# A graph layer's adjacency matrix: blocks summed and stored, against cells cleared and added by scatters

### What does this kernel compute?

```python
# x (3125, 256), src and dst (50000,), edge_weight (50000,)
H = x
for i in range(3):                                    # three hops
    msg = H[dst] * edge_weight[:, None]
    Hn = segment_sum(msg, src, num_segments=3125) @ Wn[i].T + bn[i]
    H = Hn + H @ Ws[i].T + bs[i]
    if i != 2:
        H = elu(H)
x = layernorm(x + H)
# then a graph attention layer over the same edges, heads=8, with edge features
alpha = leaky(h[src]·a_src + h[dst]·a_dst + relu(edge_attr @ edge_W.T + edge_b)·h[dst])
out = segment_sum(h[src] * segment_softmax(alpha, dst), dst)
x = layernorm(x + out + bias)
```

### What does the change do?

The adjacency matrix becomes a flat table of cells, in tiles as the hops read them, which 18 DMAs from ScalarE's queue clear. The digit sort runs first, and 70 of the low-digit scatters go out with it. One loop of 49 groups of eight columns then compares all keys (destination and source) within the group, TensorE sums the weights of equal ones over the one-hots so found, and GpSimd adds each sum to its cell by an indirect DMA with `compute_op=ALU.add`; edges that are not the last of their kind go to spare cells. A group's adds wait until those of the group before have landed. The other 322 low-digit scatters go out behind the last add, and neither they nor the destination scatters are held back to TensorE's tiles any more. The products ahead of the hops (weights, x, own terms) move from beside the digit sort to beside the add loop. All of the ranking by pair, the read-back, the one-hots, the merges and the block stores are gone.

```diff
-RANK_STEPS = {(0, 4): 40, (0, 5): 15 + 1 + 4, (0, 6): 12, (1, 0): 20, (1, 1): 20}
+AHEAD = 70
+PER_GROUP = 0
+RANK_STEPS = {(1, 0): 20, (1, 1): 35 + 1 + 4, (1, 2): 30, (1, 3): 22}
...
-        adj = dram("adjacency", [NBK + TRASH, P, SW])
+        adj = dram("adjacency", [CELLS, 1])
...
@@ SyncE @@
-            with sp.Fori(0, STEPS) as t:
...
-                for j in range(U):
-                    sp.wait_ge(s_mrg, t * U + j + 1)
-                    sp.dma_start(adj[bass.ds(to[j], 1), :, :].rearrange("b p c -> p (b c)"),
-                                 merged[:, j, :]).then_inc(s_st[j], 16)
...
+            sp.wait_ge(s_adj, 16 * EC)
...
+                        sp.dma_start(a_t[:, q % NA, 0:width(g)], tile_of(g, w)).then_inc(s_a[q % NA], 16)
@@ GpSimd @@
-            for g in range(GROUPS):
-                pool.wait_ge(s_pos, g + 1)
-                for c in range(g * U, g * U + U):
-                    pool.indirect_dma_start(
-                        out=rows_pair, in_=rec[:, c, :],
-                        out_offset=bass.IndirectOffsetOnAxis(ap=place[:, 0, c:c + 1], axis=0),
-                        in_offset=None).then_inc(s_scat, 16)
...
+            for i in range(AHEAD):
+                by_low(i)
+            pool.wait_ge(s_zero, 1 + 16 * FILLS)
+            for t in range(GROUPS):
+                pool.wait_ge(s_left, 2 * t + 2)
+                pool.wait_ge(s_ptot, t + 1)
+                if t:
+                    pool.wait_ge(s_adj, 16 * U * t)
+                for c in range(t * U, t * U + U):
+                    pool.indirect_dma_start(
+                        out=adj, in_=total[:, c:c + 1],
+                        out_offset=bass.IndirectOffsetOnAxis(ap=place[:, 0, c:c + 1], axis=0),
+                        in_offset=None, compute_op=ALU.add).then_inc(s_adj, 16)
...
+            for i in range(AHEAD + PER_GROUP * GROUPS, EC):
                 by_low(i)
...
-                        if n % BURST == 0:
-                            pool.wait_ge(s_amm, BEATS[DST_FROM + int(n * DST_BEAT)])
@@ TensorE @@
+            def key_rows(t, p, cold):
+                if not cold:
+                    pe.wait_ge(s_dup, U * t - U)
+                pe.wait_ge(s_kst, t + 1)
+                for j in range(U):
+                    i = pe.transpose(pair_rows(p)[:, j * P:(j + 1) * P], kst[:, p, j:j + 1].broadcast_to([P, P]), identf[:, :])
+                i.then_inc(s_row, 1)
+
+            def pair_sums(t, p, cold):
+                pe.wait_ge(s_dup, U * t + U)
...
+                for f in range(U):
+                    for j in range(f + 1):
+                        at = found_at(j) + (f - j) * P
+                        i = pe.matmul(pair_totals(p)[:, 3 * f:3 * f + 3], found[:, p, at:at + P],
+                                      w_parts[:, bass.ds(t * U + j, 1), :].rearrange("p c k -> p (c k)"),
+                                      start=j == 0, stop=j == f, skip_group_check=True)
+                i.then_inc(s_tot, 1)
...
-                    if (k, g, w) in ((0, 5, 14), (0, 6, 12), (1, 1, 0)):
+                    if (k, g, w) in ((1, 1, 21), (1, 2, 0), (1, 3, 14)):
                         next(side)
@@ ScalarE @@
+            act.wait_ge(s_zero, 1)
+            for i in range(FILLS):
+                act.dma_start(adj[i * P * FILL:(i + 1) * P * FILL, :].rearrange("(p c) o -> p (c o)", p=P),
+                              zeros[:, :]).then_inc(s_zero, 16)
@@ VectorE @@
+            def find_pairs(t, p, cold, last=False):
...
+                for j in range(U):
+                    n = (U - j) * P
+                    v.scalar_tensor_tensor(out=found[:, p, found_at(j):found_at(j) + n], in0=pair_rows(p)[:, j * P:U * P],
+                                           scalar=key_f[:, bass.ds(t * U + j, 1)], in1=not_before[:, 0:n], op0=ALU.is_equal,
+                                           op1=ALU.mult, accum_out=left[:, p, j:j + 1]).then_inc(s_dup, 1)
...
+            def take_totals(t, p):
+                dve.wait_ge(s_tot, t + 1)
+                v.tensor_reduce(total[:, bass.ds(t * U, U)], pair_totals(p).rearrange("p (c k) -> p c k", k=3), X,
+                                ALU.add).then_inc(s_ptot, 1)
```

More of the change, by code:

```diff
@@ L39 @@
 HI = 32
[L40 to L54, removed]
-RANK_STEPS = {(0, 4): 40, (0, 5): 15 + 1 + 4, (0, 6): 12, (1, 0): 20, (1, 1): 20}
-STARTS_AT, WORDS_AT = 16, 36
-PIECE = 56
-PAD_STEP = 18
+UP = 2 * U
+RUNG = 12
+LOW = 512
+LOW_BITS = 9
+TAILW = 64
+AHEAD = 70
+PER_GROUP = 0
+RANK_STEPS = {(1, 0): 20, (1, 1): 35 + 1 + 4, (1, 2): 30, (1, 3): 22}
+STARTS_AT, WORDS_AT = 34, 50
+PAD_STEP = 7
 FINAL = [(0, 9, 9), (9, 18, 18), (18, USED, 21)]
@@ L75 @@
 OWN_GROUPS = 4
-OWN_BANKS = (4, 5, 1, 3)
 GW = GC // P
@@ L87 @@
 ROWS_STORED = 2 * (NG - 1)
-BEATS = [n * USED + w + 1 for n in range(HOPS * NG) for w in range(USED) if n % NG < NG - 1 or w % 4 == 0]
-assert (P - 1) * PAD_STEP + NS <= N
+WIDE = PADN * GC
+TAIL0 = (NG - 1) * WIDE
+SPARE0 = TAIL0 + PADN * TAILW + 4 * TAILW
+CELLS = 10038528
+FILLS = 18
+FILL = CELLS // (P * FILLS)
+FOUND = U * (U + 1) // 2 * P
+assert GC == LOW and TAIL <= TAILW and SPARE0 + P * U <= CELLS and P * FILLS * FILL == CELLS and CELLS < 1 << 24
+assert GROUPS % 2 == 1 and PADN * (PADN + 1) + PADN < 1 << 24
+assert (P - 1) * PAD_STEP + NCD <= N
 assert USED <= 1 << WBITS and 4 * WBITS <= 24
@@ L173, in build @@
         sort = ExitStack()
[L174 to L180, removed]
+        pads = sb("pads", [P, NCD * REC], F32, sort)
+        order_i = sb("order_i", [P, EC], I32, sort)
         pad_i = sb("pad_i", [P, EC], I32, sort)
-        order_i = sb("order_i", [P, EC], I32, sort)
@@ L194, in build @@
[L194 to L217, removed]
+        zeros = sb("zeros", [P, FILL], F32, sort)
         sort.close()
@@ L224, in build @@
         work = ExitStack()
[L225 to L238, removed]
+        src_i = sb("src_i", [P, EC], I32, work)
+        dst_i = sb("dst_i", [P, EC], I32, work)
+        w_in = sb("w_in", [P, EC], F32, work)
+        cut_i = sb("cut_i", [P, EC], I32, work)
+        group_i = sb("group_i", [P, EC], I32, work)
+        iota_i = sb("iota_i", [P, NC], I32, work)
+        lane_i = sb("lane_i", [P, 1], I32, work)
+        spare_i = sb("spare_i", [P, U], I32, work)
+        tri = sb("tri", [P, P], F32, work)
+        triu = sb("triu", [P, P], F32, work)
+        x_in = sb("x_in", [P, USED, D], F32, work)
+        wraw = sb("wraw", [P, 2, D], F32, work)
+        a_cols = sb("a_cols", [P, 2, 2], F32, work)
+        b_cols = sb("b_cols", [P, 2, HOPS, 2], F32, work)
+        headmask = sb("headmask", [P, P // HD], F32, work)
+        a_blocks = sb("a_blocks", [P, 2, 2 * HEADS], F32, work)
+        ew4 = sb("ew4", [4, D], F32, work)
+        ew_parts = sb("ew_parts", [4, 3, D], BF16, work)
+        w_parts = sb("w_parts", [P, EC, 3], BF16, work)
+        cell = sb("cell", [P, EC], F32, work)
+        stride = sb("stride", [P, EC], F32, work)
+        key_f = sb("key_f", [P, EC + U], F32, work)
+        kst = sb("kst", [P, 2, U], F32, work)
+        spare_f = sb("spare_f", [P, U], F32, work)
+        not_before = sb("not_before", [P, U * P], BF16, work)
+        found = sb("found", [P, 2, FOUND], BF16, work)
+        left = sb("left", [P, 2, U], F32, work)
+        to_cell = sb("to_cell", [P, 2, U], F32, work)
+        total = sb("total", [P, EC], F32, work)
+        work.close()
         work.close()
@@ L306, in build @@
         s_keys = sem("keys_split")
[L307 to L312, removed]
         s_kst = sem("keys_staged")
         s_row = sem("keys_broadcast")
[L315 to L327, removed]
+        s_zero = sem("adjacency_cleared")
+        s_later = sem("later_edges_marked")
+        s_cell = sem("cell_step")
+        s_wp = sem("weights_split")
+        s_dup = sem("equal_pairs_found")
+        s_left = sem("last_of_equal_pairs_chosen")
+        s_tot = sem("equal_pairs_summed")
+        s_ptot = sem("pair_totals_ready")
+        s_adj = sem("totals_added_to_adjacency")
         s_dg = sem("digit_step")
@@ L458, in group_windows, with tile_of, pair_rows, pair_totals @@
             return range(GW * g, min(GW * g + GW, USED))
+        def tile_of(g, w):
+            wide = GC if g < NG - 1 else TAILW
+            at = g * WIDE + w * P * wide
+            return adj[at:at + P * wide, :].rearrange("(p c) o -> p (c o)", p=P)[:, 0:width(g)]
         quads = [(b, min(4, NB - b)) for b in range(0, NB, 4)]
+        def pair_rows(p):
+            return psum[:, (4 + 2 * p) * 512:(6 + 2 * p) * 512]
+        def pair_totals(p):
+            return bank[2 + p][:, 0:3 * U]
+        def found_at(j):
+            return sum(U - i for i in range(j)) * P
         def own_term(g, b):
             return digits[:, (2 * g + b) * GC:(2 * g + b + 1) * GC]
+        G_BANK = (0, 4, 4)
         ahead_x = [(w, min(2, USED - w)) for w in range(0, USED, 2)]
@@ L735, in _ @@
         def _(pe):
-            for c in range(0, EC, 4):
-                if c % PIECE == 0:
```

(198 more changed lines are left out.)

315 lines of the change are left out of this document (40 added, 275 removed).

### What did one profiled run look like?

How to read it: one execution, slowest core, us unless ns; L and a number is a source line. 1 busy time by engine, 2 the same in 40 slices (tenths; PEclk the granted TensorE clock), 3 DMA queues, 4 the chain that set the end, 5 groups by cost and what they waited for, 6 DMA issues and landing times.

```text
span 3494.5 us, 46957 instructions
## 1 busy us (share of the span) xinstructions
PE 2553.0 (73%) x9072; PEld 1554.9 (44%) x9073; DVE 1796.9 (51%) x4455; ACT 984.9 (28%) x2847; POOL 2046.9 (59%) x1919
## 2 busy tenths in 40 slices
PE   5455556556777777789999999999655566554994
PEld 4444445332444444434444444444434444342773
DVE  5333333368787787710379000111655555557788
ACT  2111111112666665500000000000222222222995
POOL 4655555431888788845037666553455555553996
PEclk9999999988899988899999999999777777776997
DMA  3000000001444444455544444454355555553894
GB/s 111 3 3 3 3 3 3 21 2 42 147 152 149 153 155 148 149 171 144 151 113 137 138 127 123 133 137 125 115 166 162 170 156 163 165 158 101 256 268 134
DMA packets 425668, 415.56 MB, mean 119 GB/s; under 512 B 85386, under 2 KB 411489, under 8 KB 424929
## 3 DMA queue, kind: packets, MB, share of 16 engines
q1 hardware_dynamic: 367681, 348.28, 32.2%
q0 software_dynamic: 57888, 66.23, 7.9%
HBM read 247.08 MB, written 167.17 MB: 119 GB/s over the span
## 4 chain that ended last, share of the span: by engine, by line
PE 42%; issue 19%; another core or an unknown queue 17%; SPq 10%; DVE 8%; DMA 2%; ACT 1%; POOL 1%; DVEq 0%; ACTq 0%
PE psum L1006 22%; SPq L531 7%; PE psum L1126 6%; PE psum L1081 4%; PE psum L843 1%; PE psum L995 1%; PE psum L1072 1%; SPq L530 1%; DVE digits L1577 1%; DMA adjacency<-merged 1%; DVE acc L1941 1%; PE psum L1048 1%; PE psum L1003 1%; SPq L524 1%
## 5 line engine op out<-in xcount | busy, mean ns | idle before, releaser
L698 POOL DMA_INDIRECT gath<-gat_rows,rec x416 | 400.1, 962 | 361.3 <-ACT digits L1342 169.7
L684 POOL DMA_INDIRECT rows_by_dst<-rec,place x392 | 386.0, 985 | 361.2 <-PE psum L1006 254.9
L921 PE MATMUL psum<-rhot,lw 128*128 128x256 f32 x1440 | 451.4, 457 | 181.9 <-DVE merged L1715 113.2
L642 POOL DMA_INDIRECT rows_by_pair<-rec,place x392 | 384.1, 980 | 286.2 <-DVE place L1489 169.2
L652 POOL DMA_INDIRECT rows_by_low_digit<-rec,place x392 | 410.1, 1046 | 227.4 <-issue 97.7
L1006 PE MATMUL psum<-a_t,acc 128*128 128x512 f32 x1200 | 527.1, 594 | 13.1 <-DMA a_t<-adjacency 13.1
L921 PEld LDWEIGHTS psum<-rhot,lw 128*128 128x128 f32 x1440 | 281.9, 221 | 351.5 <-issue 212.8
L1715 DVE SCALAR_TENSOR_TENSOR merged<-merged,same_of,psum 128x256 f32<-128x256 f32 x720 | 338.1, 479 | 124.7 <-DMA adjacency<-merged 62.3
L780 PE MATMUL psum<-table,ohhiT 32*128 32x16 f32 x784 | 202.0, 375 | 267.7 <-ACT table L1166 179.3
L1006 PEld LDWEIGHTS psum<-a_t,acc 128*128 128x128 f32 x1200 | 228.6, 191 | 284.2 <-issue 281.4
L1081 PE MATMUL psum<-x,acc 128*128 x832 | 288.6, 497 | 67.7 <-DVE acc L1941 47.5
(11 more groups left out here) (364 smaller groups left out, 3368.9 us busy)
## 6 DMA issues: line engine op xcount, KB each, us to landing
a_t<-adjacency SPq DMA_DIRECT2D x450, 256.0 KB
adjacency<-merged SPq DMA_DIRECT2D x721, 128.0 KB
gat_h_by_edge<-gath SPq DMA_DIRECT2D x104, 528.0 KB
gath<-gat_h_by_edge SPq DMA_DIRECT2D x104, 528.0 KB, 4.8
gath<-gat_rows,rec POOLq DMA_INDIRECT x416
rows_by_pair<-rec,place POOLq DMA_INDIRECT x392
rows_by_low_digit<-rec,place POOLq DMA_INDIRECT x392
rows_by_dst<-rec,place POOLq DMA_INDIRECT x392
```

The lines of the kernel that those rows point to most:

```text
L642: pool.indirect_dma_start(out=rows_pair, in_=rec[:, c, :], out_offset=bass.IndirectOffsetOnAxis(ap=place[:, 0, c:c + 1], axis=0), in_offse ...
L684: pool.indirect_dma_start(out=rows_dst, in_=rec[:, c, :], out_offset=bass.IndirectOffsetOnAxis(ap=place[:, 0, c:c + 1], axis=0), in_offset ...
L698: pool.indirect_dma_start(out=gath[:, g % 4, c % 4, :], out_offset=None, in_=hh_dram, in_offset=bass.IndirectOffsetOnAxis(ap=rec_i[:, c, 0 ...
L921: pe.matmul(bank[j % 4][:, 0:SW], lw[:, p, j, :], rhot[:, p, j, :], start=True, stop=True).then_inc(s_bmm, 1)
```

### What were the times without the change?

| | us |
|---|---|
| median of 3 runs | 3496.19 (3487.81 to 3515.26) |
| the profiled execution's own time | 3496.27 |
| its span | 3494.5 |
| TensorE busy | 2553.0 (73%) |
| VectorE busy | 1796.9 (51%) |
| ScalarE busy | 984.9 (28%) |
| GpSimd busy | 2046.9 (59%) |

### What was predicted before the run?

The prediction took GpSimd's scatters and landing waits to bound the add loop; 3,496 less 700 for the hops' earlier start plus 60 for TensorE's stall is 2,856 us. It forecast 2,860 us, 2,770 to 3,000 in 8 of 10 cases.

### Faster or slower?

| | before | after |
|---|---|---|
| median of 10 runs, us | 3495.49 (3487.81 to 3515.26) | 3862.11 (3850.65 to 3866.66) |
| span of the profiled execution, us | 3494.5 | 3861.7 |
| first adjacency product, us | 1509.5 | 1081.6 |
| from there to the last one's start | 946.2 | 1742.0 |
| from there to the end | 1038.8 | 1038.1 |

The account below looks back on a forecast made before the run.

Parts of the forecast that it names:

- The hops lose some of it ... about 60 us.: In the hops: 322 low-digit scatters take 406 us of GpSimd, counts come late, so TensorE stalls for about 60 us.
- The wait that I had put there: In the hops: TensorE asks for VectorE's counts about 394 us in; they come near 454, so it waits about 60 us.
- 13 us times 49 is 637.: Add loop: GpSimd's eight scatters and the wait for landing take 13 us a group, 637 us for 49 groups.
- The 6.5 us for VectorE's comparisons: Add loop: VectorE's eight comparisons of a group read 4,608 columns in some 6.5 us.
- The first add goes out at about 170.: Ahead of the add loop: setup, digit sort and 70 scatters end so that the first add goes out at about 170 us.
- The destination scatters then fit behind the hops, and the attention stage stays as it is.: Behind the hops: the destination scatters find room there, and the attention stage keeps its time.
- 700 for the earlier start of the hops: Ahead of the hops: they start at about 810 us, 700 earlier than before.
- The chance of 0.03 for slower: Whole kernel: chance given to its becoming slower by over 1%, beside 0.96 for faster by over 1%.
- adds of 3 us each: Add loop, strongest way to slower: adds cost GpSimd or its queue about 3 us, loop some 1,320, kernel about 3,540 us.

### Why was the prediction wrong?

**The main cause.** The change took away what held GpSimd's scatters apart during the hops (the three products with the adjacency matrix). Sent every 1.26 us, they slow the issue of instructions on TensorE and VectorE from 34 us behind the first one. TensorE then starts a matmul every 2.80 us in place of 0.43, and the hops take 1,742 us in place of 946. With a pause behind every eighth scatter, and nothing else changed, the kernel takes 3,261 us and not 3,862; with a short clearing ahead of each scatter (1.48 us from one to the next, no wait for landings) it takes 3,275. The kernel before, with only its own waits ahead of the scatters removed, went from 3,487 to 3,988.

**"The hops lose some of it ... about 60 us."** This is the step that failed. I priced the 322 low-digit scatters by what they take on GpSimd, and took TensorE's pace beside them from hops in which every scatter waited for a tile. The longest run without a pause in those hops is 15 scatters, 18 us (2147.8 to 2165.4), with TensorE at full pace. Over 200 us of them only 131 scatters went out (one in 1.53 us), against 157 now. The hops lost 796 us, 13 times the term. The wait that I had put there never came up in the changed kernel, because TensorE was late itself: the records were back near 1,510, and the first tile product of the second hop started at 1,743. It did come up once the slowing was removed: VectorE then waited 147.6 us, and TensorE behind it 111.1.

**The sign was in the trace of the kernel before.** Outside the hops, in the digit sort, 28 low-digit scatters go out there with nothing that holds them back, 1.29 us apart, the first at 740.4 and the last at 775.3. Busy time in the 20 us at their start, in the next 20 and in the 20 behind them (the columns are the stretch, its length, busy us and instructions of PE, PEld, DVE, ACT and POOL, then the granted clock, the DMA share and GB/s):

```profile
740.00:760.00 20.00, 14.03 (x53) 8.24 (x54) 17.39 (x42) 2.24 (x6) 15.11 (x15) 0.91 0.03 5
760.00:780.00 20.00, 4.24 (x12) 1.78 (x10) 3.78 (x8) 0.74 (x2) 12.56 (x13) 0.56 0.03 3
780.00:800.00 20.00, 14.33 (x49) 8.00 (x49) 17.19 (x41) 2.64 (x8) 0.00 (x0) 0.84 0.00 0
```

TensorE falls from 14 us to 4 and VectorE from 17 to 4, and both are back behind the last scatter. VectorE's first long gap begins 18.5 us behind the first scatter. That this is the same slowing is read from the likeness; no run took these 28 apart.

**"13 us times 49 is 637."** The mechanism held, GpSimd bounds the loop, and VectorE had finished its part at 605 of 1,078 us. The size was off: an add occupies GpSimd for 1.55 us and not 0.96, so the loop took 851 us. Writing in place of adding gave 232 us back, although VectorE was slowed beside the plain writes. The 6.5 us for VectorE's comparisons did not follow from the row that I named (0.41 us for 192 columns makes 9.8 us for 4,608), but they came out: eight take 6.5 us. The Trainium skill's page "DMA: Bandwidth & Descriptors", section "SWDGE vs HWDGE vs iDMA", says that accumulating during a DMA goes only through GpSimd's software path; no run here tried another engine. Each added cell is also a packet of its own, as far as the counts tell: 117,994 packets under 512 B with adds and 74,090 with plain writes, 112 more for each of the 392 scatters, as 128 packets against 16 would make.

**"The first add goes out at about 170."** It went out at 224.8. GpSimd's first scatter waited for the records (62 us), which ScalarE wrote only behind the issue of the 18 clearing DMAs. Then 70 scatters 1.28 us apart ran from 68 to 157, and from 97 on TensorE's gaps grew up to 15 us: the same slowing, about 30 us behind the first scatter. GpSimd then waited 67 us for VectorE's first sums, which stand behind the slowed sort. This term and the loop's (55 and 214 us) made the hops start at 1,081.6 in place of 810.

**"The destination scatters then fit behind the hops, and the attention stage stays as it is."** Both held, but by luck: the scatters ended at 2,371 us, the gathers began at 2,847, and 1,038 us lie behind the last product, before and after. The slow hops had left the scatters that much time. With a pause behind every eighth scatter the hops ended at 2,186 and the scatters at 2,212, VectorE waited 40.9 us for the records by destination, and 1,074 us lay behind the last product.

**The sum.** I had 3,496 less 700 for the earlier start of the hops plus 60 for what they lose; it should have read 3,496 less 428 plus 796. The chance of 0.03 for slower rested on adds of 3 us each; the way by which it did get slower was not on my list.

**Not contention for the DMA engines.** They were 11% busy in the slow stretch, and 54% busy at full pace with the pauses. The Trainium skill's page "DMA: Bandwidth & Descriptors", section "Issuing engines are not separate DMA queues", says that DMAs of all issuing engines run on the same 16 DMA engines and interleave; by that rule a shortage would show as busy DMA engines and late tiles, and the trace shows neither: the gaps lie between matmuls of one tile. Nor did the scatters pile up in their queue: from 1100 to 1500 us GpSimd sent 304, and the queue moved 9,696 packets, 32 for each to within half a per cent. What links GpSimd's scatters to other engines' issue stays open, no run here shows it. So does the exact border in the hops, where 1.35 us slows and 1.48 does not, and why an engine can keep its pace for a while: with the pacing waits removed from the kernel before, TensorE ran 48 matmuls at close to full pace some 100 us into the scatters.

### What carries over to other kernels?

Waits that look like mere pacing may be what keeps a side stream harmless: before removing one, look for a stretch of the trace in which the stream ran unpaced for as long as it will. When an engine's gaps are put down to "issue" and stand between instructions that share one wait, look at what the other engines do in the same stretch and for how long. Beside these hops a side stream of GpSimd's small scatters was better spaced on purpose, by work or by a wait, than sent as fast as it goes; how much distance is enough has to be read on the engines beside it, as VectorE was still slowed in another loop at a mean of 1.48 us.

### What did the runs show of the hardware?

- Indirect scatters of 128 rows of 32 B beside the hops: at 1.26 us apart TensorE slows after 31 us of products and a matmul starts every 2.80 us; at 1.35 us it slows after 41 us and 258 matmuls run in 200 us (95 at 1.26, 497 without slowing); at 1.48 us no slowing was seen over 480 us.
- Plain scatters of 128 cells of 4 B, eight at 1.28 us and then a wait (11.8 us a group, 1.48 on the mean), beside VectorE's comparisons: VectorE busy for 137 of 200 us, against 184 beside adds 1.86 us apart.
- The first gap came 18.5 us behind the first scatter (VectorE in the kernel before, 740.4 to 758.9) to 42 us (VectorE in the changed kernel, 1849.0 to 1891.1), and the last one ended 4 us behind the last scatter (775.3 to 779.3) to 28 us (1500.4 to 1528.1): it lags at both ends, by no fixed time.
- In the slow stretch of the hops starts mostly stand at whole multiples of 0.70 us from one another on TensorE (2.80, 2.10, 1.40).
- TensorE's granted clock fell to its lower level, 1.2 GHz (0.50), behind the first gaps and not ahead of them, so the low clock does not explain the gaps.
- Adds by scatter, 1.86 us apart with a pause after eight, ran for 851 us, and VectorE's 92% busy time between 400 and 600 us beside them shows no slowing.
